# First attention: the maxima's rows sent by ScalarE's queue instead of GpSimd's

## What was changed

The function `place_top` moves from GpSimd's program to ScalarE's. GpSimd called it once per step, after its splits; ScalarE calls it at v = 3, after the exponent of that place. The transfers themselves, their sizes and their semaphores stay.

```diff
+ROWS_AT = 3
...
+            def place_top(b):
+                act.wait_ge(top_rows_ready, b + 1)
+                for j in range(2):
+                    act.dma_start(q_stack[64 * j + STACK:64 * j + STACK + 3, b % SLOTS, :, :],
+                                  top_rows[24 * j:24 * j + 24, :]).then_inc(top_in[b % SLOTS], 16)
...
                 for v in range(UNITS):
-                    if third is not None and v == 3:
+                    if third is not None and v == ROWS_AT:
                         rows_out(third)
                     if fourth is not None and v == 9:
                         outs_out(fourth, 1)
                     b, u = unit_of(v, third, fourth)
                     if b is not None:
                         exponent(b, u)
+                    if third is not None and v == ROWS_AT:
+                        place_top(third)
...
-            def place_top(b):
-                pool.wait_ge(top_rows_ready, b + 1)
-                for j in range(2):
-                    pool.dma_start(q_stack[64 * j + STACK:64 * j + STACK + 3, b % SLOTS, :, :],
-                                   top_rows[24 * j:24 * j + 24, :]).then_inc(top_in[b % SLOTS], 16)
...
-                if third is not None:
-                    place_top(third)
```

## The computation

```python
scores = jnp.einsum('bdhn,bdhm->bhnm', q, k) / np.float32(np.sqrt(HD))
prob = jax.nn.softmax(scores, axis=-1)
x = jnp.einsum('bhnm,bdhm->bdhn', prob, v)
out = jnp.einsum('oi,bin->bon', Wm, x.reshape(b, d_model, n)) + bm[None, :, None]
...
x = x + jnp.tanh(g_xattn[0]) * _L0_xattn_ref(_layernorm(x, axis=-1), ctx_2048, ctx_2048, ...)
```

## Baseline

| what | value |
|---|---|
| median of 3 runs | 1386.44 us (1385.8 to 1387.44) |
| the profiled execution's own time | 1381.25 us |
| its span, by the profile | 1379.4 us |
| TensorE, VectorE, ScalarE, GpSimd busy over the span | 1223.8, 824.5, 636.7, 625.3 us |
| one stretch of the first attention, 224.70 to 241.20 us (16.50 us): TensorE, VectorE, ScalarE, GpSimd busy | 15.81, 14.79, 11.43, 8.09 us |
| TensorE's waits that the maxima's rows ended (matmul ps_score, weight load ps_prob, matmul ps_prob) | 9.2 us in 11, 1.3 us in 1, 0.8 us in 1 |
| the maxima's rows, issue to landing, least, median, greatest | 2.0, 2.3, 3.6 us |

### One profiled run, no edit

One profiled execution on the slowest core, in us unless ns is written; L12 is line 12 of the kernel. 1 busy time (PEld: TensorE's weight loads), 2 busy tenths in 40 slices (PEclk: granted clock), 3 DMA queues, 4 the chain that ended last, 5 costly groups with the idle time before them and its releaser, 6 DMA issues. The chain is left out here.

```text
span 1379.4 us, 25073 instructions
## 1 busy us (share of the span) xinstructions
PE 1223.8 (89%) x7096; PEld 773.8 (56%) x7096; DVE 824.5 (60%) x2197; ACT 636.7 (46%) x1769; POOL 625.3 (45%) x717
## 2 busy tenths in 40 slices
PE   2689999983589999999999999998999999999998
PEld 1233343331256656666666666666677777777775
DVE  6878888853356766667666676665443333433445
ACT  1156776772345545454555554544333333333332
POOL 4334444421333354545544455543316656656561
PEclk9999999995699999999999999999999999999999
DMA  8444444414997021120200000001936666666667
GB/s 304 95 103 114 115 110 104 112 26 149 352 351 219 5 63 37 36 61 29 69 23 21 29 29 29 21 29 41 342 95 110 104 105 109 104 106 108 104 98 199
DMA packets 140842, 146.91 MB, mean 107 GB/s; under 512 B 13544, under 2 KB 132936, under 8 KB 140456
## 3 DMA queue, kind: packets, MB, share of 16 engines
q1 hardware_dynamic: 116648, 114.74, 29.2%
q0 software_dynamic: 24064, 30.57, 13.1%
HBM read 68.70 MB, written 76.16 MB: 105 GB/s over the span
## 5 line engine op out<-in xcount | busy, mean ns | idle before, releaser
L1859 POOL DMA_INDIRECT token_sums<-h_results,h_rows x128 | 197.4, 1542 | 158.8 <-DVE h_results L1838 84.0
L528 ACT ACTIVATE probs<-ps_prob 128x512 f32<-128x512 f32 x256 | 147.3, 597 | 76.8 <-PE ps_prob L294 74.0
L447 DVE TENSOR_REDUCE top<-ps_score 128x2 f32<-128x512 f32 x256 | 168.2, 678 | 16.0 <-PE ps_score L294 13.7
L1687 PE MATMUL h_ps_gu<-w_gu,h_x_t 128*128 x512 | 173.1, 460 | 0.1
L1700 ACT ACTIVATE h_act_gate<-h_ps_gu 128x176 f32<-128x176 f32 x160 | 50.7, 317 | 253.1 <-PE h_ps_gu L1687 253.1
L1821 DVE TENSOR_TENSOR h_h<-h_ps_gu,h_act_gate 128x176 f32<-128x176 f32 x160 | 54.5, 341 | 150.9 <-ACT h_act_gate L1700 144.6
L1677 PE MATMUL h_ps_y<-w_down,h_h_t 88*128 x512 | 134.5, 385 | 0.0
L988 PE MATMUL g_ps_proj<-w_q,g_x_t 128*128 128x512 f32 x256 | 122.4, 601 | 9.6 <-ACT g_values L1379 9.6
L1050 PE MATMUL g_ps_x<-w_o,g_out_t 128*128 128x256 f32 x512 | 121.3, 380 | 0.9 <-ACT g_out_t L1399 0.9
L294 PE MATMUL ps_score<-k_stack,q_stack 48*128 48x256 bf16 x512 | 94.6, 290 | 27.3 <-DVE top L447 12.6
L771 POOL DMA_INDIRECT expert_rows<-r_xn,r_send_row x96 | 99.6, 1038 | 37.6 <-issue 24.4
(11 more groups left out here) (232 smaller groups left out, 2526.3 us busy)
## 6 DMA issues: line engine op xcount, KB each, us to landing
expert_rows<-empty SPq DMA_DIRECT2D x3, 6800.0 KB, 44.4
h_rows<-expert_rows SPq DMA_DIRECT2D x128, 136.0 KB, 2.5
stack_scratch<-parts SPq DMA_DIRECT2D x192, 64.0 KB, 2.0
w_gu<-in_d_gu SPq DMA_DIRECT2D x32, 352.0 KB
q_stack<-stack_scratch SPq DMA_DIRECT2D x32, 192.0 KB, 3.3
k_stack<-stack_scratch SPq DMA_DIRECT2D x32, 192.0 KB, 4.3
expert_rows<-empty SPq DMA_DIRECT2D x1, 5848.0 KB, 24.7
w_down<-in_d_down SPq DMA_DIRECT2D x8, 704.0 KB
```

What stands on the lines that cost most here:

```text
L447: dve.tensor_reduce(top[:, b % 2, half, j, 2 * couple:2 * couple + 2], ps_score[j][:, :].rearrange("p (k n) -> p k n", k=2), AX, ALU.max). ...
L528: act.activation(probs[:, couple % 2, half, j], ps_prob[j][:, :].rearrange("p (k n) -> p k n", k=2), ACT.Exp, scale=float(HD0) ** -0.5).th ...
L1687: mm = pe.matmul(ps_gu[s % 2][:, 0:2 * FE].unsqueeze(1), x_t[:, (turns(s) - 1) % 2, k, :], up_weights(s, k), start=(k == 0), stop=(k == KE ...
L1859: pool.indirect_dma_start(keep.sums[n % 2][:, :], bass.IndirectOffsetOnAxis(ap=rows[:, n % ROWS_AHEAD, :].bitcast(U32)[:, ROW_TOKEN:ROW_TO ...
```

## Timing with the edit

Run time went down by 0.67%.

| what | before | after |
|---|---|---|
| median of 18 runs each | 1385.61 us (1376.85 to 1396.82, and one of 2950.72) | 1376.02 us (1370.54 to 1382.4) |
| ratio to the kernel before | 1 | 0.9933, 95% interval 0.9915 to 0.9951 |
| first to last copy of the maxima's rows (16 copies) | 65.42 to 299.47 us, 234.05 us | 65.79 to 293.65 us, 227.86 us |
| TensorE's waits that the maxima's rows ended, groups added | 11.3 us | 1.0 us |
| the same, each wait counted once | 10.5 us in 12 | 1.0 us in 2 |

The kernel is 0.67% faster, 9.3 us by the ratio, where 3 us were forecast. The one execution of before at 2950.72 us is left out of the ratio. Two separate gains show in the two profiles, 6.2 us between the copies and 2.6 us at the end of the stage.

A forecast was written before the change was run, and what follows sets the result against it. TensorE (15.81 us) and VectorE (14.79) nearly fill a 16.50 us stretch; of 11.3 us of waits 6 to 7 go, some 3 to 4 reach the end, less 1 us on ScalarE. Likeliest 1383.3 us, range 1379.5 to 1388.5.

The forecast's parts named there:

- the first mechanism: First attention: TensorE's waits for both transfers of the maxima's rows, 11.3 us in all, are the ceiling of the direct gain.
- GpSimd's freedom is worth nothing: GpSimd loses 1.2 us of issue per batch in the first attention, worth nothing as it idles for microseconds there anyway.
- half of the saved waiting reaches the end, as VectorE is 90% busy: First attention: of 6 to 7 us less waiting, about half, some 3 to 4 us, shortens the kernel.
- half to two thirds of the waits would go: TensorE's waits for the maxima's rows in the first attention: 6 to 7 us of 11.3 us go.
- The pair's landing: Second transfer of a batch's rows lands 2.7 us after GpSimd's old start, against 2.9 us before.
- the slow case: GpSimd's second transfer of the rows landing up to 4.2 us after its issue start, instead of 2.9 us.
- The cost on ScalarE: Two issues, about 1.1 us, precede ScalarE's second exponent; mostly absorbed, matmuls some 0.1 us late, 1 us in all.
- The feared line-up behind SyncE's writes: Hardware queue lines up behind SyncE's stack writes, holding TensorE 0.4 us per batch, 16 times: 1392 us; slower overall 0.17.

## Afterwards

### Why the prediction was wrong

It forecast 3 us of gain and a range down to 1379.5 us; the measured median is 1376.0 us, 9.3 us less than before by the ratio. The direction and the first mechanism (TensorE waits less for the maxima's rows) were right.

**The main cause.** The gain has two parts. First, ScalarE's transfers of the maxima's rows are there before TensorE needs them, and GpSimd's mostly were not: TensorE's waits for them fell from 10.5 to 1.0 us (11.3 to 1.0 with one wait counted twice), and the first attention's 16 copies of the rows out of PSUM, one per batch, came within 227.9 us instead of 234.1. With ScalarE's issue only 0.47 us later, and GpSimd just as free, 8.0 us of such waits were listed again and the kernel took 1384.7 us against 1385.7 before. Second, the exit of the stage lost 2.6 us: GpSimd's drain there came behind 32 transfers of its own before, and behind none now. With that drain alone taken out of the kernel before, the gap fell from 2.96 to 0.56 us and the kernel took 1381.7 us.

The two parts, 6.2 and 2.6 us, make 8.8 us where the medians give 9.3. That they agree so closely is partly luck: they are from one execution of each kernel, the one of before 4.4 us under its median and the one of after 5.5 us over its own, and the span of the copies changes from one execution to the next (237.4 us in the kernel before with only its exit changed).

**Step that failed: GpSimd's freedom is worth nothing.** The prediction said so because GpSimd idles for microseconds in each step. Inside the steps that holds. But the chain of the stage's exit goes through GpSimd, and there the gap was 0.32, 0.41, 1.95 and 2.96 us with 0, 1, 16 and 32 transfers of GpSimd in the stage, 0.08 to 0.10 us for each. This term of 2.6 us was put at nothing in the sum, and it is nearly the size of the whole forecast.

**Step that failed: half of the saved waiting reaches the end, as VectorE is 90% busy.** The share came out near a half, but by luck, as the reason doesn't hold. In the eleven steady steps (second to thirteenth copy), where VectorE is that busy (13.7 us of work in a step of 15.15), each wait but the longest passed on but for 0.2 us: a step with a wait of 1.21 us took 16.17 us, one with 0.49 us took 15.44, one without 15.15. VectorE's maxima wait in the program for the scores that TensorE makes, so it stood too: around the end of the wait of 1.39 us it was busy for 0.00 us from 214.00 to 214.50. In the first step and the last three, 2.7 us less of waiting made the copies' span only 0.1 us shorter. Over all, 9.0 us of waiting went between the first and the last copy, and 4.8 us of that came through as such. The busy share did not tell here how a wait passes; the lengths of steps with and without it did.

**Term that was mis-sized: half to two thirds of the waits would go.** Nine tenths went, 9.5 of 10.5 us. The prediction had ScalarE issue at the end of its exponent, 0.2 us later than GpSimd. The trace shows the issue beside the running exponent, as soon as the copy had ended: 0.40 us behind the copy's start, where GpSimd's came at 0.67. The pair's landing was taken too short on both sides. For ScalarE's it had 2.5 us from the first issue (0.53 and 2.0), and the waits that show it ended after 3.0 to 3.5 us. For GpSimd's it had 2.9 us, with 4.2 as the slow case, and eight of the eleven steady steps before needed 3.1 to 4.3 us. TensorE comes to the batch's transposed scores about 3.55 us behind the copy. Issued at 0.40 us, a pair that takes 3.2 us is just in time; GpSimd's, issued at 0.67, had to be there within 2.9 us, and in those eight steps it was not.

**Left out: the clock.** The wait of 1.39 us was put down at 1.39 us. Its step was 2.6 us over the others, as TensorE went on at a granted clock of 0.66 in the next 5 us; 1.4 of the 6.2 us are this. In another execution of the same steps two waits of 1.85 and 1.77 us made steps of 18.2 and 19.2 us. At an equal mean granted clock the executions of the two kernels differ by 4 to 6.5 us, not by 9.3.

**The cost on ScalarE: 1 us was put in the sum, none shows.** The second exponent behind the copy starts 1.14 us later than before, but the pair after it at the same 2.8 us behind the copy, and the steps without waits are 15.15 us in both kernels. ScalarE's two issues took 1.50 us where 1.1 was reckoned, and that was absorbed too. The feared line-up behind SyncE's writes, at 1392 us, did not show; the profile lists ScalarE's transfers under a queue of their own, q10 (864 packets), beside SyncE's q1.

Left open: whether the low clock at the end of the first attention in the profiled execution of the changed kernel (26.7 us from the last copy to the last result, against 20.4 before) has become more or less likely by the change. Two of 18 executions had that mean clock; the profiled execution of the changed kernel with one more transfer of GpSimd had the same fall, at 0.50 from 300 to 320 us.

### What to carry to other kernels

Compare the period of steps with and without a wait in the trace before discounting the wait by another engine's busy share: here waits of 0.5 to 1.3 us in the steady steps passed on but for 0.2 us, while those of 1.39, 1.77 and 1.85 us made their steps 2.6, 4.0 and 3.1 us longer, the clock's fall with them, and those in the last steps hardly counted. Where a wait needs several transfers, take the time from the first issue to the last landing, with its spread. A wait for a transfer can stand under another engine's name in a list of waits, as 1.15 us stood under VectorE here; a step that is too long shows it (16.10 us against 15.15). Look also at the exit of a stage in which GpSimd issued transfers: 32 of them cost 2.6 us there, after all had landed long ago.

### What the runs showed of the hardware

- ScalarE's issue of a transfer did not wait for the end of the activation ahead of it in program order: it began 0.13 us behind that activation's start in the kernel after (221.66 against 221.53 us) and 0.01 us with the issue one exponent later (239.55 against 239.54). Each issue took 0.73 us, GpSimd's 0.60, and in the step shown of the kernel after the next activation started 0.10 us behind the second issue's end.
- Two transfers of 12 KB each from GpSimd, back to back, were both there 3.1 to 4.3 us behind the first issue where a wait in a steady step of the kernel before shows it, and 4.7 us in the two longest waits of the kernel before without its drain; from ScalarE 3.5 us in the kernel after and 3.0 to 3.4 us with the issue one exponent later. Where a wait shows it, ScalarE's pair was the quicker and the more even. The profile lists the transfers under different queues: GpSimd's under q0 (software_dynamic, 1024 packets between 50 and 480 us in the kernel before, none in the kernel after), ScalarE's under q10 (hardware_dynamic, 864 packets in the kernel after, none in the kernel before). Why the one pair lands sooner no run shows.
- Issuing the pair took no less time on ScalarE (1.50 us against 1.20); the pair began 0.27 us earlier and landed sooner, tenths of a microsecond that decided whether TensorE waited in a step.
- GpSimd's drain at the exit of a stage: the gap there grew by 0.08 to 0.10 us for each transfer that GpSimd had issued in the stage (0.32, 0.41, 1.95 and 2.96 us with 0, 1, 16 and 32), though in the kernel before TensorE's wait for the last had ended 21.5 us before GpSimd's last work did. Without the drain, 32 transfers left 0.56 us of 2.96.
- Waits of 1.39, 1.77 and 1.85 us of TensorE for the rows were followed by a fall of the granted clock from 1.00 to 0.50 for some microseconds (0.66 in the mean of 5 us, 0.67 of 4.03 us and 0.59 of 4.16 us); behind waits of 1.21 and 1.34 us in the kernel before it stayed at 1.00. In the step of 17.74 us it was back at 1.00 from 218.50 us, after 3 us at 0.50 in which TensorE was recorded busy throughout. It did not come back everywhere: from 300 to 320 us of the kernel after it stayed at 0.50 with TensorE recorded busy for 17.95 us. What brings the clock back no run shows.
